# Partner rows of the rotary products: single transfers with a ring of two, or pairs with a ring of four, and another order of the first loads

## The chip, the cores and the metric

The kernel runs on one core of a Trainium2 chip. The metric is the time of one execution in microseconds (us) on the device. The engines of a core, each with its own instruction stream, are TensorE (PE in the rows, PEld for its weight loads), VectorE (DVE), ScalarE (ACT), GpSimd (POOL) and SyncE (SP, which here only issues DMAs). They meet by semaphores alone.

## What is computed

Two decoder layers over 128 sequences of 64 tokens of width 128 (8192 tokens). Layer 0 is a cross attention with 16 heads of 64, rotary positions and a layer norm. Layer 1 has a self attention and a cross attention, 16 heads of 8 each, and a feed-forward part with one shared expert and the best two of eight experts.

```python
q = rope((x @ Wq).reshape(B, Sq, 16, 64)); k = rope((ctx @ Wk)...); v = (ctx @ Wv)...
# rope: x1, x2 = x[..., 0::2], x[..., 1::2]
#       r1 = x1 * cos - x2 * sin;  r2 = x2 * cos + x1 * sin
attn = softmax(where(mask, q k^T / 8, -1e9)); x = layernorm(x + (attn v) @ Wo) * gamma + beta
h = x + mha(rmsnorm(x), rmsnorm(x), tgt_mask)            # 16 heads of 8
h = h + mha(rmsnorm(h), encoder_output, src_mask)
hn = rmsnorm(h); logits = hn @ gate_w.T; top 2 of 8, softmax of the two
out = h + shared(hn) + sum of the two chosen experts(hn), each w2 silu(w1 hn)
```

## The kernel before

The tokens are cut into 16 groups of 512 (four tiles of 128). The weights stay in SBUF. A loop over turns p from -2 to 16 works on four groups at once, one stage each: stage C projects group p+2 to q and k, stage Z does attention of layer 0 for group p+1, stage A the two attentions of layer 1 for group p, stage B the norm, the shared expert and the routing for group p-1. Turns 1 to 13 hold all four stages; the first and the last ones only some. After the loop the routed rows are fetched and go through the experts in 136 tiles, and the sums are stored.

Nothing schedules this at run time. The table `ORDER` (lines 49 to 79) lists for each engine the steps of one turn, and every engine walks its own list (`iteration` in each block), waiting on semaphores where a step needs another engine's. A step is named by kind and numbers. Those that matter here:

- LD: TensorE turns x_s and c_s (the group's rows), ScalarE copies them out. IN is SyncE's issue of these loads.
- QK-n, n from 0 to 15: one 128-column product of q (n under 8) or k, of 512 tokens. TensorE does it into one of three PSUM banks used in turn, VectorE makes cos times it (`qk` or `wide`, line 844) and sin times it (line 852). The two halves of a rotary pair lie on different partitions, so SyncE moves the sin product to the partner rows, 32 partitions at a time (four DMAs `part_m<-part_s`, line 474), and GpSimd adds it (line 536). `part_s` and `part_m` have two places each (a ring of two); in turn -2 two halves of `prob` serve as two more. VectorE's sin product of QK-n waits for GpSimd's addition of QK-(n-2).
- V-t (line 1100): the values of tile t. S-a.t: the scores of tile t, a = 0 for layer 0, 1 and 2 for the attentions of layer 1; TensorE puts mask and products into the one pair of score banks (1124, 1135, 1142), VectorE takes the maximum and subtracts it into `prob` (860, 865), ScalarE makes the exponential. SM-t: sum and reciprocal (876, 881). PT: `prob` turned, PV: times the values, ON: the result turned (1209) after VectorE's division `o`, W: the output product and VectorE's sum into h.
- RN, XN: ScalarE scales a tile of h to its norm, TensorE turns it (1204), ScalarE copies it to nT. QV, KM: the projections of layer 1 and the masked copies of its keys, on ScalarE and GpSimd (567).
- HX, HN: the same for the norm ahead of the experts (`hn`, line 753). UP, DN: shared expert; DN ends with VectorE's `acc` (977), which frees its bank. LG: 21 small VectorE operations that choose the experts (923 to 950). RK, SC: the ranks, and GpSimd's scatter of the queue.
- ST: ScalarE issues the stores of `hn` to `rows` and of `acc` to `base` in HBM. HX of the next turn writes `hn` again and waits for the landing of `rows`.
- RE: SyncE loads residual and the mask of layer 0 (three DMAs). RM: the other masks. MB: VectorE turns masks to biases, SyncE swaps their halves (`bias<-bias`), and S-0.0 of the next turn waits for that and for GpSimd's addition of QK-15.

In turn -2 only stage C runs, with the loads in front of it.

```python
ring = 4 if is_zero(ic) else 2
if n >= ring:
    after(dve, "pool_qk", ic, n - ring)
elif not is_zero(ic):
    after(dve, "pool_qk", ic - 1, n + 2 * NC0 - 2)
```

Of the kernel before, what the change touches and what calls it, by code (L numbers as in the profile page):

```python
# [140 lines left out]
def build(nc, x, ctx, m0, m1, m2, wq, wk, wv, wo, gamma, beta, norms, l1w, gw, w1, w2, cos, sin, ident,  # L141
# [24 lines left out]
    with ExitStack() as stack:  # L166
# [45 lines left out]

        def partners(n, alone):


            if alone and n % 4 >= 2:
                half = slice(n % 2 * G, n % 2 * G + G)
                return prob[:, 0, half], prob[:, 1, half]
            return part_s[:, n % 2], part_m[:, n % 2]

# [49 lines left out]
        gate, dst_f, far, past = sb("gate", [P, tiles]), sb("dst_f", [P, tiles]), sb("far", [P, tiles]), sb("past", [P, tiles])  # L270
# [5 lines left out]
        w1b = part_s[:]  # L276
# [42 lines left out]
        s_w0, s_wv, s_w1, s_w2, s_l1 = sem("load_wqk"), sem("load_wv"), sem("load_w1"), sem("load_w2"), sem("load_l1")  # L319
# [4 lines left out]
        s_move = [sem(f"partners_moved{r}") for r in range(4)]  # L324
# [99 lines left out]
        def _(sp):  # L424
            sp.dma_start(cos_s[:], cos).then_inc(s_tab, 16)
# [976 lines left out]
```

## Time and profile before

| what | value |
| --- | --- |
| median of 3 runs | 2112.31 us (2109.49 to 2116.87) |
| the profiled execution | 2118.33 us, span 2116.5 us |
| mean granted TensorE clock of it | 0.94 |
| busy in the span | TensorE 84%, VectorE 69%, ScalarE 57%, GpSimd 54% |
| turn -2 (first to second LD of TensorE) | 0 to 73.3 us |
| start of the full turns | about 224 us |
| end of the loop | about 1693 us |

The span is what lies between the first and the last instruction. Busy shares are means over parts with different limits: the loop, where TensorE works nearly all the time, the start, and the expert part behind 1712 us.

### The profile page before, as it was taken

The numbers are of one execution on the slowest core, as the hardware profiler recorded it, in microseconds if no ns is written. First come the engines' busy times: TensorE is split into PE (matmuls) and PEld (weight loads), VectorE is DVE, ScalarE is ACT, GpSimd is POOL, SyncE is SP. The second block draws the span as 40 slices with busy tenths as digits, with TensorE's granted clock in tenths as the row PEclk, the third lists the DMA queues.
The fourth block names the chain that finished last, engine by engine and source line by source line (L and its number), as shares of the span: only waits on it lengthen the run. The fifth ranks groups of instructions, "written<-read, shape, count | busy, mean of one in ns | idle before, by whom it ended". The sixth has DMA issues, their size and how long they took to land. (4 is left out here: it accounts for less than half of the span.)

```text
span 2116.5 us, 56730 instructions
## 1 busy us (share of the span) xinstructions
PE 1772.6 (84%) x21708; PEld 1254.8 (59%) x21708; DVE 1458.0 (69%) x2784; ACT 1200.4 (57%) x2609; POOL 1148.4 (54%) x1100
## 2 busy tenths in 40 slices
PE   4679898999999898989899998989887558888870
PEld 1346565666666565656566665656564357777770
DVE  3458787777878786878778696878764445655552
ACT  0347676666777675767676676667675323333330
POOL 3345364646456464646464555545442267777773
PEclk8789999999999999999999999999998779999995
DMA  4332222313132222223232312222102012222117
GB/s 128 101 79 57 55 68 57 75 48 87 43 76 52 71 57 66 67 57 68 56 77 52 82 47 70 52 66 59 48 12 83 21 46 71 68 69 70 53 52 238
DMA packets 149432, 142.99 MB, mean 68 GB/s; under 512 B 54904, under 2 KB 102656, under 8 KB 148896
## 3 DMA queue, kind: packets, MB, share of 16 engines
q1 hardware_dynamic: 117088, 108.65, 19.9%
q0 software_dynamic: 12880, 18.12, 3.1%
q10 hardware_dynamic: 19200, 12.59, 2.3%
q8 instruction: 180, 2.95, 0.7%
q14 instruction: 84, 0.69, 0.2%
HBM read 47.36 MB, written 22.17 MB: 33 GB/s over the span
## 5 line engine op out<-in xcount | busy, mean ns | idle before, releaser
L860 DVE TENSOR_REDUCE rowmax<-banks 128x16 f32<-128x1024 f32 x192 | 234.2, 1220 | 170.8 <-PE banks L1135 89.9
L665 ACT ACTIVATE prob<-prob 128x1024 f32<-128x1024 f32 x192 | 203.0, 1057 | 90.3 <-DVE prob L865 90.1
L677 ACT COPY probT<-turn 128x512 f32<-128x512 f32 x384 | 206.0, 588 | 84.6 <-PE turn L1157 83.4
L865 DVE TENSOR_TENSOR prob<-banks,rowmax 128x1024 f32<-128x1024 f32 x192 | 235.1, 1225 | 6.6
L536 POOL TENSOR_TENSOR wide<-wide,part_m 128x512 f32<-128x512 f32 x128 | 162.5, 1275 | 132.4 <-DMA part_m<-part_s 132.1
L536 POOL TENSOR_TENSOR qk<-qk,part_m 128x512 f32<-128x512 f32 x120 | 152.0, 1271 | 151.0 <-DMA part_m<-part_s 150.5
L542 POOL TENSOR_TENSOR prob<-prob,rowinv 128x1024 f32<-128x1024 f32 x64 | 121.6, 1900 | 189.2 <-DVE rowinv L881 189.1
L578 POOL DMA_INDIRECT queue<-entry,slot x128 | 129.8, 1014 | 156.7 <-DVE slot L964 128.0
L1157 PE MATMUL turn<-ident_s,prob 128*128 128x128 f32 x1536 | 202.7, 275 | 4.5 <-POOL prob L542 3.9
L1157 PEld LDWEIGHTS turn<-ident_s,prob 128*128 128x128 f32 x1536 | 173.2, 141 | 53.7 <-issue 22.5
L852 DVE TENSOR_TENSOR part_s<-banks,sin_s 128x512 f32<-128x512 f32 x248 | 169.4, 683 | 47.0 <-POOL wide L536 23.9
L658 ACT COPY v<-banks 64x512 f32<-64x512 f32 (+1 forms) x320 | 151.8, 494 | 48.1 <-PE banks L1100 45.8
L567 POOL TENSOR_SCALAR k<-kp,headmask_s 128x512 f32<-128x512 f32 x96 | 149.0, 1562 | 22.1 <-ACT kp L704 22.0
L1185 PEld LDWEIGHTS turn<-v,probT 128*64 128x64 f32 x4096 | 130.6, 138 | 51.1 <-ACT probT L677 40.1
L605 POOL DMA_INDIRECT prob<-rows,src x136 | 132.4, 973 | 46.2 <-issue 41.2
L615 POOL DMA_INDIRECT parts<-residual,dst x136 | 134.0, 985 | 41.6 <-issue 40.5
L1185 PE MATMUL turn<-v,probT 128*64 128x18 f32 x4096 | 142.5, 212 | 16.5 <-ACT probT L677 16.5
L1091 PE MATMUL banks<-xT,wq_s 128*128 128x512 f32 x256 | 130.8, 616 | 28.2 <-DVE acc L977 19.0
L1100 PE MATMUL banks<-wv_s,cT 128*128 128x512 f32 x256 | 146.3, 701 | 9.7 <-DVE part_s L852 6.9
L1326 PE MATMUL banks<-nT,part_s 128*128 128x128 f32 x1088 | 147.2, 279 | 2.7 <-ACT nT L795 1.4
L1091 PE MATMUL banks<-cT,wk_s 128*128 128x512 f32 x256 | 138.3, 628 | 11.6 <-DVE part_s L852 11.6
L795 ACT ACTIVATE nT<-turn,norms_s 128x128 f32<-128x128 f32 x136 | 49.9, 367 | 159.6 <-PE turn L1305 159.6
(161 smaller groups left out, 3867.2 us busy)
## 6 DMA issues: line engine op xcount, KB each, us to landing
part_m<-part_s SPq DMA_DIRECT2D x992, 64.0 KB, 2.0
k<-parts SPq DMA_DIRECT2D x32, 256.0 KB, 4.1
x_s<-in_x SPq DMA_DIRECT2D x16, 256.0 KB, 3.2
c_s<-in_ctx SPq DMA_DIRECT2D x16, 256.0 KB, 3.6
residual<-in_x SPq DMA_DIRECT2D x16, 256.0 KB, 4.7
m_s<-in_m SPq DMA_DIRECT2D x32, 128.0 KB, 3.6
rows<-hn ACTq DMA_DIRECT2D x16, 256.0 KB
base<-acc ACTq DMA_DIRECT2D x16, 256.0 KB
```

What stands on the lines that cost most here:

```text
L536: done(nc.gpsimd.tensor_tensor(into, into, partners(n, is_zero(ic))[1], ALU.add), "pool_qk")
L567: ins = nc.gpsimd.tensor_scalar(k1[:, :, hh], kp[:].rearrange("p (b s) -> p b s", b=B), headmask_s[:, hh:hh + 1], None, ALU.mult)
L658: ins = nc.scalar.copy(into[:, n * heads:(n + 1) * heads], src[:, :, cc])
L665: done(nc.scalar.activation(pr, pr, ACT.Exp, scale=float((D1 if a else D0) ** -0.5)), stream("act_exp", a))
L677: done(nc.scalar.copy(probT[:, 4 * half:4 * half + 4], turn[:, half, :]), stream("act_pt", a))
L852: done(nc.vector.tensor_tensor(partners(n, is_zero(ic))[0].rearrange("p (b s) -> p b s", b=B), src, tab[1], ALU.mult), "dve_sin")
L860: link(nc.vector.tensor_reduce(rowmax[:], sc, AX.X, ALU.max), "A" if a else "Z")
L865: done(nc.vector.tensor_tensor(pr, sc, rowmax[:].unsqueeze(2).to_broadcast([P, H, S]), ALU.subtract), stream("dve_sub", a))
L1091: done(nc.tensor.matmul(pj(step, 0), w[:, n % NC0], src, start=True, stop=True), "pe_qk")
L1157: ins = nc.tensor.transpose(turn[:, half, j * P:(j + 1) * P], prob[:, half_of_ring(a, t, g), jj * P:(jj + 1) * P], ident_s[:])
L1185: ins = nc.tensor.matmul(turn[b * S:(b + 1) * S, 0, j * w:(j + 1) * w], probT[:, j, b * S:(b + 1) * S], v1[:, t, b, j].rearrange("p c d -> ...
L1326: ins = nc.tensor.matmul(banks[:, j % 4, c * P:(c + 1) * P], w1b[:, j % 2, c * P:(c + 1) * P], xTe[:, j % 2], start=True, stop=True)
```

## The change

Five things. (1) The sin products move in pairs: `part_s` and `part_m` get four places, SyncE waits for the second product of a pair and moves both with four DMAs of twice the size; VectorE's product n waits for addition n-4 in all turns. `prob` is no longer borrowed. (2) SyncE's first loads are ident, x, ctx, wq, wk; the other tables are issued by ScalarE, before its first step. (3) The loads are waited for by their own semaphores (ident, wq, wk), not all tables and both weights together. (4) wv, wo, the weights of layer 1 and the gate are issued by ScalarE once wk has landed, no longer by SyncE behind QK-7. (5) All five lists of `ORDER` are new. Two small tiles of the expert part lie in other memory (`far`, `past`), which moves nothing.

```diff
     "sp": """
-    IN RM QK-0 QK-1 QK-2 QK-3 QK-4 QK-5 QK-6 QK-7 QK-8 QK-9 QK-10 QK-11 QK-12 QK-13 RE QK-14 QK-15 MB-0 MB-1
+    IN QK-0 QK-1 QK-2 RM QK-3 QK-4 QK-5 QK-6 RE QK-7 MB-0 MB-1
...
-            sp.dma_start(cos_s[:], cos).then_inc(s_tab, 16)
-            sp.dma_start(sin_s[:], sin).then_inc(s_tab, 16)
...
+            sp.dma_start(ident_s[:], ident).then_inc(s_ident, 16)
...
-                            sp.dma_start(wq_s[:], wq).then_inc(s_w0, 16)
-                            sp.dma_start(wk_s[:], wk).then_inc(s_w0, 16)
+                            sp.dma_start(wq_s[:], wq).then_inc(s_wq, 16)
+                            sp.dma_start(wk_s[:], wk).then_inc(s_wk, 16)
...
-                        n = step[1]
-                        after(sp, "dve_sin", ic, n)
-                        before, moved = partners(n, is_zero(ic))
+                        pair = step[1]
+                        after(sp, "dve_sin", ic, 2 * pair + 1)
+                        at = slice(pair % 2 * 2, pair % 2 * 2 + 2)
                         for quad in range(4):
                             to = quad ^ 1
-                            sp.dma_start(moved[32 * to:32 * to + 32], before[32 * quad:32 * quad + 32]).then_inc(s_move[n % 4], 16)
...
+                            sp.dma_start(part_m[32 * to:32 * to + 32, at], part_s[32 * quad:32 * quad + 32, at]).then_inc(s_move[pair % 2], 16)
...
-                        pool.wait_ge(s_move[n % 4], 64 * (n // 4 + 1) + ic * (64 * NC0 // 2))
+                        pool.wait_ge(s_move[n // 2 % 2], 64 * (n // 4 + 1) + ic * (64 * NC0 // 2))
...
+            act.dma_start(cos_s[:], cos).then_inc(s_tab, 16)
...
             iteration(-2, "C")
+            act.wait_ge(s_wk, 16)
+            act.dma_start(wv_s[:], wv).then_inc(s_wv, 16)
...
-                        ring = 4 if is_zero(ic) else 2
-                        if n >= ring:
-                            after(dve, "pool_qk", ic, n - ring)
+                        if n >= 4:
+                            after(dve, "pool_qk", ic, n - 4)
                         elif not is_zero(ic):
-                            after(dve, "pool_qk", ic - 1, n + 2 * NC0 - 2)
+                            after(dve, "pool_qk", ic - 1, n + 2 * NC0 - 4)
```

What the new lists do, at three places. TensorE, at the passage from one full turn to the next, before the change: ON-2.3 and W-2.3 end the turn, V-0 begins the next, then XN-1.0 and XN-1.1.

```order
L1209 MATMUL work<-ident_s,o 128x128
L1198 MATMUL work<-l1w_s,o1T 128x128
L1100 MATMUL banks<-wv_s,cT 128x512 x2
L1204 MATMUL work<-ident_s,xn 128x128 x2
L1230 MATMUL banks<-ident_s,hn 128x128 x4
L1124 MATMUL banks<-bias,ident_b 64x512 x4
L1135 MATMUL banks<-wide 64x64 x32
L1204 MATMUL work<-ident_s,xn 128x128
L1080 MATMUL banks<-ident_s,x_s 128x128 x4
```

The same place after it.

```order
L1203 MATMUL work<-ident_s,o 128x128
L1192 MATMUL work<-l1w_s,o1T 128x128
L1198 MATMUL work<-ident_s,xn 128x128
L1094 MATMUL banks<-wv_s,cT 128x512 x2
L1198 MATMUL work<-ident_s,xn 128x128
L1224 MATMUL banks<-ident_s,hn 128x128 x4
L1118 MATMUL banks<-bias,ident_b 64x512 x4
L1129 MATMUL banks<-wide 64x64 x32
L1198 MATMUL work<-ident_s,xn 128x128
L1072 MATMUL banks<-ident_s,x_s 128x128 x4
```

XN-1.0 moved from behind V-0 to ahead of it, right behind W-2.3; V-0 now lies between XN-1.0 and XN-1.1.

VectorE in the first third of a full turn, before: the last operations of LG, then DN (`acc`), QK-0, QK-1 and S-1.0 (rowmax and prob).

```order
L948 COPY entry<-route_s 128x8
L949 COPY entry<-g 128x4
L950 TENSOR_TENSOR entry<-e,g 128x4
L977 SCALAR_TENSOR_TENSOR acc<-banks,h 128x512
L844 TENSOR_TENSOR qk<-banks,cos_s 128x512
L852 TENSOR_TENSOR part_s<-banks,sin_s 128x512
L844 TENSOR_TENSOR qk<-banks,cos_s 128x512
L852 TENSOR_TENSOR part_s<-banks,sin_s 128x512
L860 TENSOR_REDUCE rowmax<-banks 128x16
L865 TENSOR_TENSOR prob<-banks,rowmax 128x1024
```

After, first the start of LG, with what stands ahead of it:

```order
L837 TENSOR_TENSOR qk<-banks,cos_s 128x512
L844 TENSOR_TENSOR part_s<-banks,sin_s 128x512
L837 TENSOR_TENSOR qk<-banks,cos_s 128x512
L844 TENSOR_TENSOR part_s<-banks,sin_s 128x512
L837 TENSOR_TENSOR qk<-banks,cos_s 128x512
L844 TENSOR_TENSOR part_s<-banks,sin_s 128x512
L915 COPY lg<-banks 128x32
L918 TENSOR_REDUCE top<-lg 128x4
L919 TENSOR_TENSOR eq<-lg,top 128x32
```

and its end, with what follows:

```order
L941 COPY entry<-g 128x4
L942 TENSOR_TENSOR entry<-e,g 128x4
L852 TENSOR_REDUCE rowmax<-banks 128x16
L857 TENSOR_TENSOR prob<-banks,rowmax 128x1024
L969 SCALAR_TENSOR_TENSOR acc<-banks,h 128x512
L837 TENSOR_TENSOR qk<-banks,cos_s 128x512
L844 TENSOR_TENSOR part_s<-banks,sin_s 128x512
L852 TENSOR_REDUCE rowmax<-banks 128x16
L857 TENSOR_TENSOR prob<-banks,rowmax 128x1024
```

QK-0, QK-1 and now QK-2 stand ahead of LG, S-1.0 right behind it, and `acc` behind S-1.0.

ScalarE at the end of a full turn, before: the stores of ST, S-2.2 (prob), and so on to ON-2.3, the squares of LN-3 and W-2.3 and the two RN (`xn`); HX (`hn`) is the next row.

```order
L770 DMA rows<-hn 128x4x128
L772 DMA base<-acc 128x4x128
L665 ACTIVATE prob<-prob 128x1024
L741 COPY o1T<-work 128x128
L677 COPY probT<-turn 128x512 x2
L665 ACTIVATE prob<-prob 128x1024
L741 COPY o1T<-work 128x128
L677 COPY probT<-turn 128x512 x2
L731 ACTIVATE square,meansq<-h 128x129 x3
L741 COPY o1T<-work 128x128
L731 ACTIVATE square,meansq<-h 128x129 x2
L747 ACTIVATE xn<-h,rstd 128x128 x2
```

After: W-2.2's square, ST, ON-2.3, LN-3 and W-2.3, two RN, HX, and XN-1.0's copy.

```order
L710 ACTIVATE square,meansq<-h 128x129
L749 DMA rows<-hn 128x4x128
L751 DMA base<-acc 128x4x128
L720 COPY o1T<-work 128x128
L710 ACTIVATE square,meansq<-h 128x129 x2
L726 ACTIVATE xn<-h,rstd 128x128 x2
L732 ACTIVATE hn<-h,rstd 128x128 x4
L672 ACTIVATE nT<-work,norms_s 128x128
L726 ACTIVATE xn<-h,rstd 128x128
L637 COPY v<-banks 64x512 x4
```

The stores moved down past S-2.2, ON-2.1, PT-2.2, S-2.3, ON-2.2 and PT-2.3, to four steps ahead of the RN and HX. XN-1.0's copy (nT) stays right behind HX. Further on in the lists, TensorE's DN-0, DN-1 and RK stand behind more products than before (QK-0 to QK-5 are done ahead of V-1), QK-9 stands ahead of W-1.3, and GpSimd's SC-0 stands behind QK-0.

## Rows read from the trace of the kernel before

**Rows 1.** Timeline of the first 75 us: start, duration, engine, what, count [idle before, releaser].

```profile
4.49 0.43 SPq L441 DMA_DIRECT2D x_s<-in_x  x1
...
10.52 1.09 PE L1080 MATMUL banks<-ident_s,x_s 128*128 128x128 f32 x4 [10.52 <-DMA x_s<-in_x]
...
17.23 5.05 SPq L474 DMA_DIRECT2D part_m<-part_s  x8
...
21.36 1.27 POOL L536 TENSOR_TENSOR qk<-qk,part_m 128x512 f32<-128x512 f32 x1 [18.84 <-DMA part_m<-part_s]
...
46.50 2.49 POOL L536 TENSOR_TENSOR qk<-qk,part_m 128x512 f32<-128x512 f32 x2 [6.26 <-DMA part_m<-part_s]
...
62.36 1.24 SPq L467 DMA_DIRECT2D bias<-bias  x2
...
73.25 1.11 PE L1080 MATMUL banks<-ident_s,x_s 128*128 128x128 f32 x4 [5.75 <-DMA x_s<-in_x]
```

**Rows 2.** Stretches: length, busy time of PE, PEld, DVE, ACT, POOL, clock, DMA, GB/s.

```profile
0.00:73.30 73.30, 28.82 (x113) 12.41 (x113) 23.41 (x36) 4.77 (x7) 22.00 (x26) 0.78 0.50 138
330.00:1310.00 980.00, 903.24 (x12120) 606.61 (x12120) 770.14 (x1461) 665.47 (x1459) 534.96 (x500) 0.97 0.27 63
528.90:623.70 94.80, 88.11 (x1214) 59.73 (x1213) 77.83 (x147) 66.93 (x148) 53.54 (x50) 1.00 0.26 64
```

**Rows 3.** Groups of TensorE's matmuls, 330 to 1310 us: busy, mean ns | idle before.

```profile
L1091 PE MATMUL banks<-xT,wq_s 128*128 128x512 f32 x160 | 79.6, 600 | 14.6 <-DVE acc L977 14.6
...
L1198 PE MATMUL work<-l1w_s,o1T 128*128 128x128 f32 x160 | 34.6, 300 | 8.9 <-ACT o1T L741 8.9
L1204 PE MATMUL work<-ident_s,xn 128*128 128x128 f32 x80 | 25.8, 322 | 12.2 <-ACT nT L693 12.2
L1209 PE MATMUL work<-ident_s,o 128*128 128x128 f32 x80 | 25.3, 317 | 22.8 <-DVE o L915 22.1
...
L1080 PE MATMUL banks<-ident_s,c_s 128*128 128x128 f32 x40 | 6.8, 297 | 3.0 <-DMA c_s<-in_ctx 3.0
```

**Rows 4.** Timeline of the end of turn 8, 1003 to 1010 us.

```profile
1006.48 1.25 POOL L536 TENSOR_TENSOR qk<-qk,part_m 128x512 f32<-128x512 f32 x1 [5.16 <-DMA part_m<-part_s]
...
1007.77 0.69 DVE L852 TENSOR_TENSOR part_s<-banks,sin_s 128x512 f32<-128x512 f32 x1 [2.58 <-POOL qk L536]
...
1009.10 0.45 PE L1209 MATMUL work<-ident_s,o 128*128 128x128 f32 x1 [3.13 <-DVE o L915]
```

**Rows 5.** Timeline of the passage from turn 14 to turn 15, which has no V.

```profile
1586.70 0.30 PE L1209 MATMUL work<-ident_s,o 128*128 128x128 f32 x1 [0.77 <-DVE o L915]
...
1589.11 0.45 PE L1204 MATMUL work<-ident_s,xn 128*128 128x128 f32 x1 [1.20 <-ACT xn L747]
...
1589.33 1.28 ACT L753 ACTIVATE hn<-h,rstd 128x128 f32<-128x128 f32 x4
```

**Rows 6.** DMA issues by kind: count, KB each, median us from issue to landing.

```profile
out_y<-k ACTq DMA_DIRECT2D x16, 256.0 KB, 4.2
...
queue<-in_pads SPq DMA_DIRECT2D x1, 528.0 KB, 6.7
```

**Rows 7.** Groups of turn -1, 66 to 136 us.

```profile
L1100 PE MATMUL banks<-wv_s,cT 128*128 128x512 f32 x16 | 9.7, 739 | 6.9 <-DVE part_s L852 6.9
```

**Rows 8.** Timeline of the first third of turn 9, 1022 to 1042 us.

```profile
1024.97 0.96 PE L1236 MATMUL banks<-gw_s,hn3T 128*128 128x8 f32 x8
...
1025.96 0.19 DVE L923 COPY lg<-banks 128x32 f32<-128x32 f32 x1 [0.32 <-PE banks L1236]
...
1027.60 4.65 POOL L567 TENSOR_SCALAR k<-kp,headmask_s 128x512 f32<-128x512 f32 x3
...
1032.88 0.16 DVE L950 TENSOR_TENSOR entry<-e,g 128x4 f32<-128x4 f32 x1
...
1037.00 0.30 PEld L1100 LDWEIGHTS banks<-wv_s,cT 128*128 128x128 f32 x2
...
1038.91 0.41 PE L1124 MATMUL banks<-bias,ident_b 64*64 64x512 bf16 x4
```

More of the change, by code:

```diff
@@ L211, in build @@
         k1 = sb("k1", [P, B, H // 2, S])
[L213 to L219, printed above, removed]
         k1_flat = k1[:].rearrange("p b h s -> p (b h s)")
@@ L269, in build @@
         lists = prob[:].rearrange("p n (s f) -> p n s f", f=2)[:, :, 0:P]
-        gate, dst_f, far, past = sb("gate", [P, tiles]), sb("dst_f", [P, tiles]), sb("far", [P, tiles]), sb("past", [P, tiles])
+        gate, dst_f = sb("gate", [P, tiles]), sb("dst_f", [P, tiles])
+        far, past = (m[:].bitcast(F32).rearrange("p t s -> p (t s)")[:, 0:tiles] for m in (m1_s, m2_s))
         dst, src = sb("dst", [P, tiles], I32), sb("src", [P, tiles], I32)
@@ L323, in build @@
         s_swap0, s_swap1 = sem("bias0_swapped"), sem("bias12_swapped")
-        s_move = [sem(f"partners_moved{r}") for r in range(4)]
+        s_move = [sem(f"partners_moved{r}") for r in range(2)]
         s_out = [sem(f"stored{r}") for r in range(4)]
@@ L533, in iteration @@
                         n = step[1]
-                        pool.wait_ge(s_move[n % 4], 64 * (n // 4 + 1) + ic * (64 * NC0 // 2))
+                        pool.wait_ge(s_move[n // 2 % 2], 64 * (n // 4 + 1) + ic * (64 * NC0 // 2))
                         into = qk2[ic % 2][:, n]
-                        done(nc.gpsimd.tensor_tensor(into, into, partners(n, is_zero(ic))[1], ALU.add), "pool_qk")
+                        done(nc.gpsimd.tensor_tensor(into, into, part_m[:, n % 4], ALU.add), "pool_qk")
                     elif kind == "PT" and step[1] == 0:
@@ L1023, in _ @@
             made(nc.vector.tensor_copy(dst_f[:], work[:, 256:256 + tiles]))
-            made(nc.vector.tensor_scalar(far[:], dst_f[:], float(tokens), -float(tokens), ALU.is_ge, ALU.mult))
-            made(nc.vector.tensor_scalar(past[:], dst_f[:], 2.0 * tokens, -float(tokens), ALU.is_ge, ALU.mult))
-            made(nc.vector.tensor_tensor(far[:], far[:], past[:], ALU.add))
-            nc.vector.tensor_tensor(src[:], dst_f[:], far[:], ALU.add)
+            made(nc.vector.tensor_scalar(far, dst_f[:], float(tokens), -float(tokens), ALU.is_ge, ALU.mult))
+            made(nc.vector.tensor_scalar(past, dst_f[:], 2.0 * tokens, -float(tokens), ALU.is_ge, ALU.mult))
+            made(nc.vector.tensor_tensor(far, far, past, ALU.add))
+            nc.vector.tensor_tensor(src[:], dst_f[:], far, ALU.add)
             nc.vector.tensor_copy(dst[:], dst_f[:]).then_inc(s_table, 1)
@@ L1088, in iteration @@
                             if is_zero(ic):
-                                pe.wait_ge(s_w0, 32)
+                                pe.wait_ge(s_wq, 16)
+                        if n == NC0 and is_zero(ic):
+                            pe.wait_ge(s_wk, 16)
                         w, src = (wq_s, xT[:]) if n < NC0 else (wk_s, cT[:, ic % 3])
```

69 lines of the change are left out of this document (34 added, 35 removed).

## The prediction, made before the changed kernel ran

> **What bounds the kernel now.** I read the stretches first. The steps between two loads of a group (980 us for ten turns of the loop) keep TensorE busy for 903 us, VectorE for 770, so a turn is 98.0 us of which TensorE idles 7.7 [rows 2]. The first 73.3 us hold only 28.8 us of TensorE's work [rows 2]. So two questions decide: what the start waits for, and what ends TensorE's 7.7 us of idle time in each turn.
>
> The start: TensorE waits for x_s until 10.52, though its issue stands at 4.49 behind eight tables. Then SyncE issues the partner rows of two products in 5.05 us, that is 0.63 a transfer, four transfers a product: 2.5 us each for sixteen products, while GpSimd's addition takes 1.27. The first addition starts 4.13 after the first issue. One landing is later than the rhythm (6.26 of idle before 46.50), and the swap of the mask follows at 62.36, the second group's x_s at 73.25 [rows 1].
>
> The turns: TensorE's idle time by group of its matmuls, over ten turns, is 22.8 before ON, 14.6 before the products (it waits for `acc`), 12.2 before XN, 8.9 before W of layer 1, 3.0 for c_s [rows 3]. The wait before ON is one step, ON-2.3, and the timeline shows where it comes from: GpSimd idles 5.16 for the partner rows of QK-13, VectorE's QK-15 then waits 2.58 for that addition, as the ring has two places, and ON-2.3 waits 3.13 for VectorE's `o` [rows 4]. Where no QK stands in the way the same wait is 0.77 [rows 5].
>
> **The change at the start.** x_s and c_s are issued right behind the identity: 3.3 us earlier (seven issues of 0.47). It landed 6.0 after its issue; with fewer ahead of it this falls too, by at most the difference to a usual load. I take 4.5 in all (3.3 to 6). The first move now needs two products, one more VectorE step of about 1.3 (two operations of 0.69 that overlap a little): it is issued at about 14.0 instead of 17.23.
>
> Then the pairs. Nothing in the trace moves 128 KB within SBUF. Lower bound: issue and landing stay those of 64 KB, 0.63 an issue and 4.13 from the first issue to the addition; upper: both scale with size, 1.27 an issue [rows 1]. I take the lower one: a 256 KB load from HBM costs 0.43 to issue (the x_s row), so an issue does not grow with bytes. A pair then costs 2.5 us of SyncE, as one product did. The next limit is the ring: the second sin product of a pair waits for the second addition of the pair two before it, so two pairs take 4.1 (issue to landing) + 2 x 1.27 + 0.7 = 7.4 us. From the first pair's issue to the end of the eighth's: 3 x 7.4 for pair 6, 2.5 for its issue, 2.1 for the three loads of RE between, 2.5 for pair 7, 0.7 for the mask: 30.0, against 45.1 before (17.23 to 62.36). The big weights (1.5 MB) now follow wk and meet the first pair instead of the tenth product; the 6.26 shows what such a meeting costs, of which about 1.3 is rhythm; a ring of four hides half, I take 2.5. So the mask swap, and with it the second x_s, comes 3.2 + 15.1 - 2.5 = 15.8 us earlier (12 to 19).
>
> In turn -1 the same ring held VectorE, and TensorE waited 6.9 us for a sin product ahead of V-0 of the next turn [rows 7]. Most of this goes: 4 us (0 to 6.9). **Start: -20 us (-13 to -25).**
>
> **The change in a turn**, for each of 13 full turns (1 to 13), by the rows of the orders shown above.
> - ON-2.3: with a ring of four, QK-15 no longer waits for QK-13's rows: 2.28 to 0.77, -1.5 [rows 3, 5]. It can't gain more; it gains 1.0 if VectorE is late otherwise.
> - XN-1.0 now stands ahead of V-0, right behind W-2.3. It needs VectorE's addition, ScalarE's square and RN-1.0. Where this order already occurs (turn 15 has no V) TensorE waits 1.20 [rows 5]: +1.2.
> - The next two XN: 1.2 together before [rows 3]. Before the change V-0 covers ScalarE's RN and HX (1.28 us, [rows 5]). Now ScalarE does HX ahead of XN-1.0's copy, and HX waits for the last store of `rows`, which ST issues just ahead of ON-2.3 instead of two score steps earlier. From TensorE's ON-2.3 to HX it is 2.6 us (1586.70 to 1589.33), and the issue stands some 1.3 ahead of that: about 4 us for the landing [rows 5]. A 256 KB store to HBM takes 4.2 to land; ours is followed at once by a second one, and the nearest row for 512 KB written is 6.7 [rows 6]. At 4.2 nothing is lost; at 6.7 HX is 2.7 late, of which about 1 us lies under V-0. I take the middle, +0.4 (-0.5 to +1.7).
> - QK-2's wait for `acc` (1.45) goes: between DN-1 and the product that needs its bank now stands other work. -1.45 [rows 3].
> - VectorE now does three products ahead of LG. Its chain for LG is 7.1 us (1025.96 to 1033.04), 6.8 without its own wait; LG's matmuls start at 1024.97. New: QK-0 ready at about 1026.1, three products of 1.2 to 1.3, LG, S-1.0 of 2.5: `prob` of S-1.0 is done at 1039.1. TensorE wants S-1.1 at 1038.9 less the lost 1.45, less V-1 (1.98) and RK (0.3) which moved behind it, plus two more products (two matmuls of 0.60 that overlap, 0.9 each, [rows 3]): 1037.0. It waits 2.0 (1.2 to 2.6) [rows 8]. S-1.0 comes 3.5 earlier and meets GpSimd's KM-1, done at 1032.25: +0.3. Sum +2.3.
> - W-1.3 has QK-9 ahead of it, so its 0.45 goes (half of the 8.9 of rows 3, the other half, W-2.3, stays): -0.45.
> - c_s: TensorE comes to it later: -0.3 [rows 3].
> The sum is +0.2 a turn (-1.3 to +1.6), 13 turns: **+3 us (-17 to +21)**. That the additions of GpSimd wait for whole pairs costs nothing: S-0.0 needs QK-15's at about 4.5 us into the next turn, and sin 15, four issues and a landing end some 1.5 us ahead of the two additions that it still needs; without that cover it is up to 0.8. The turns after 13 and the expert part have the same work: 0.
>
> Sum: 2118.3 (the profiled execution, with a span of 2116.5) - 20 + 3 = 2101. That execution was 6 us above the median of its three runs, so for the median 2112.3 - 17 = **2095**.
>
> **A rule against the row.** The row of the 256 KB store says 4.2 us [rows 6]. The Trainium skill, *DMA: Bandwidth & Descriptors*, in its section on the anatomy of one DMA, fits 2.0 us plus bytes over 436 GB/s, 2.6 us for such a store, and adds that the receipt "can cause a surprisingly long delay especially when the write target is HBM". By its formula the third item would be -0.5 and the turn -0.7; by its warning it would be at the upper end. The trace sides with the warning (4.2 against 2.6).
>
> **Rivals.**
> - *The turns gain too.* The turn from 528.9 to 623.7 ran at the full clock throughout (1.00, 2.4 GHz) in 94.8 us, the mean is 98.0 at 0.97 [rows 2]. If the shorter ON wait keeps it up, 13 turns gain up to 3.2 each, half of it likely: -20 more, 2075. Against it: the idle time only moves over the boundary (XN-1.0). Chance 0.22.
> - *The doubled transfers cost double.* Issue 1.27: the start stays bound by SyncE and gains only the early loads: -5, 2110. Against it the issue of x_s. 0.08.
> - *VectorE becomes the bound*: LG holds S-1.0 and all that follows, S-1.1's wait of 3.3 instead of 2.0: 13 x 1.3 = +17, 2112, no change. 0.13.
> - *The stores (the other side).* HX waits on `rows` each turn. The start's 20 are eaten once the turn loses over 1.5 us beyond my +0.2; at a landing of 8 us HX is 4 late, 3 uncovered, 13 x 2.6 = +34: 2129. For it: two stores at once, at the same time as pair 7, RE and the swaps on the same DMA engines. Against: 4.2 [rows 6]. 0.12.
> - Forecast: 0.45, its own range 2085 to 2105.
>
> **How the numbers follow.** A change within 0.3% (6 us: 2106 to 2119) is what a measurement of this kernel can't tell from none. Faster: 0.45 + 0.22 + parts of the next two, 0.10: 0.77. Same: 0.14. Slower: 0.09, the larger part of the stores. The range of 8 in 10 reaches from the first rival to the edge of no change: 2072 to 2113.
>
> **What would show it.** TensorE's second LD at about 57 instead of 73.3, SyncE's issue of a pair in 2.5 us, turn 0's LD about 20 us earlier. In a turn: ON before W-2.3 waits 0.8, the first XN 1.2 for ScalarE's `xn`, S-1.1 2 us for VectorE's `prob`, none for `acc`. A ScalarE `hn` that idles for a DMA means the store. I am wrong if issues of pairs take over 0.7 us, if GpSimd's additions gate S-0.0, or if the clock in the turns differs from 0.97.

## The result and the profile after

| kernel | median | runs | ratio to before, 95% interval |
| --- | --- | --- | --- |
| before | 2120.21 us (2109.49 to 2131.8) | 20 | |
| changed | 2109.28 us (2104.25 to 2114.26) | 20 | 0.9946, 0.993 to 0.9961 |
| changed, second time, another chip | 2105.94 us (2101.93 to 2114.7) | 9 | 0.9973, 0.9954 to 0.9992 |

The change makes the kernel 0.3 to 0.5% faster: 11 and 8 us between the medians, where I had forecast 17. The profiled execution took 2114.26 us (span 2112.1, clock 0.925), the slowest of its 20; against the profiled one of before that is only 4. So I compare parts of the spans, and medians apart.

| part of the span | before | after | difference |
| --- | --- | --- | --- |
| to the LD of turn 1 | 231.1 | 211.7 | -19.4 |
| from there to the LD of turn 13 | 1179.8 | 1185.7 | +5.9 |
| from there to the last RK (turn 16) | 277.2 | 285.6 | +8.4 |
| the rest | 428.4 | 429.1 | +0.7 |

The start gained what was forecast, and in this pair of executions three quarters of it were given back in the loop. First the start, in the timeline of the changed kernel's first 57 us (start, duration, engine, what [idle before, releaser]), beside [rows 1]:

```profile
1.18 0.42 SPq L426 DMA_DIRECT2D x_s<-in_x  x1
...
4.53 1.08 PE L1072 MATMUL banks<-ident_s,x_s 128*128 128x128 f32 x4 [4.53 <-DMA x_s<-in_x]
...
13.91 27.46 SPq L459 DMA_DIRECT2D part_m<-part_s  x28
...
19.29 4.92 POOL L515 TENSOR_TENSOR qk<-qk,part_m 128x512 f32<-128x512 f32 x4 [16.76 <-DMA part_m<-part_s]
...
46.85 1.16 SPq L452 DMA_DIRECT2D bias<-bias  x2
...
56.00 1.11 PE L1072 MATMUL banks<-ident_s,x_s 128*128 128x128 f32 x4 [2.31 <-DMA x_s<-in_x]
```

The first move is issued at 13.91 (forecast 14.0), the swap of the mask at 46.85 instead of 62.36, 15.5 earlier (forecast 15.8), the second LD at 56.00 (about 57).

Then ten turns, from the LD of turn 2 to that of turn 12, as a stretch and as groups of TensorE's matmuls (busy, mean ns | idle before, releaser), beside [rows 2] and [rows 3]:

```profile
310.90:1298.60 987.70, 917.97 (x12122) 614.60 (x12122) 789.08 (x1461) 663.07 (x1461) 534.38 (x500) 0.95 0.26 63
```

```profile
L1085 PE MATMUL banks<-xT,wq_s 128*128 128x512 f32 x160 | 82.6, 611 | 0.0
...
L1118 PE MATMUL banks<-bias,ident_b 64*64 64x512 bf16 x480 | 50.7, 411 | 24.7 <-DVE prob L857 23.2 <-POOL qk L515 0.2
...
L1192 PE MATMUL work<-l1w_s,o1T 128*128 128x128 f32 x160 | 35.4, 305 | 6.9 <-ACT o1T L720 6.9
...
L1198 PE MATMUL work<-ident_s,xn 128*128 128x128 f32 x81 | 26.9, 333 | 16.7 <-ACT xn L726 12.0 <-ACT nT L672 4.6
...
L1203 PE MATMUL work<-ident_s,o 128*128 128x128 f32 x80 | 24.8, 310 | 7.7 <-DVE o L907 7.7
```

Ahead of ON the idle time fell from 22.8 to 7.7 and ahead of the products from 14.6 to 0, as forecast. W lost 2.0. XN gained 4.5 where I had forecast 16: the 12.0 ahead of XN-1.0 are there, but the two XN behind it wait 4.7 instead of 12.2, and I had expected them to wait 4 longer. The score steps (L1118, the mask of S), for which my sum had some 20 at S-1.1, went from 2.6 to 24.7, nearly all of it for VectorE's `prob`, but 19.7 of it stand at another step, S-2.2, which my sum did not have. The granted clock of the ten turns is 0.95 instead of 0.97. VectorE's busy time rose from 770 to 789 us for the same 1461 operations.

The changed list of VectorE has the layer norm steps LN (L893 and L895) in other places: LN-0 and LN-1 together right behind W-0.1 and ahead of S-2.0, LN-2 behind QK-12; before, LN-0 stood there alone, and LN-1 and LN-2 stood behind QK-11. These are the same two groups of LN in ten turns of the kernel before:

```profile
L901 DVE SCALAR_TENSOR_TENSOR h<-h,moments,gamma_s 128x128 f32<-128x128 f32 x40 | 15.8, 395 | 0.0
...
L903 DVE SCALAR_TENSOR_TENSOR h<-h,rstd,beta_s 128x128 f32<-128x128 f32 x40 | 14.2, 354 | 1.4
```

In the changed kernel one of them takes 1078 and 575 ns in the mean (nine turns, the lines stand below). The timeline of turn 8 shows where this comes from and what it leads to:

```profile
961.22 1.89 POOL L521 TENSOR_TENSOR prob<-prob,rowinv 128x1024 f32<-128x1024 f32 x1
...
961.58 1.68 DVE L893 SCALAR_TENSOR_TENSOR h<-h,moments,gamma_s 128x128 f32<-128x128 f32 x1
...
963.66 1.27 POOL L515 TENSOR_TENSOR qk<-qk,part_m 128x512 f32<-128x512 f32 x1
...
963.72 1.36 DVE L893 SCALAR_TENSOR_TENSOR h<-h,moments,gamma_s 128x128 f32<-128x128 f32 x1
...
969.38 2.55 POOL L515 TENSOR_TENSOR qk<-qk,part_m 128x512 f32<-128x512 f32 x2
...
969.92 0.89 DVE L893 SCALAR_TENSOR_TENSOR h<-h,moments,gamma_s 128x128 f32<-128x128 f32 x1
...
970.84 1.24 DVE L895 SCALAR_TENSOR_TENSOR h<-h,rstd,beta_s 128x128 f32<-128x128 f32 x1
...
974.53 0.41 PE L1118 MATMUL banks<-bias,ident_b 64*64 64x512 bf16 x4 [1.96 <-DVE prob L857]
```

Each stretched operation ends 0.15 us behind the end of one of GpSimd's: 961.58 + 1.68 = 963.26 beside 963.11, 963.72 + 1.36 = 965.08 beside 964.93, 969.92 + 0.89 = 970.81 behind the first of the two additions (2.55 us together from 969.38), 970.84 + 1.24 = 972.08 beside 971.93. LN-0, LN-1 and LN-2 take 5.8 us a turn, 3.7 more than where GpSimd idles (0.7 each) and 3.5 more than before the change. `prob` of S-2.1 is late by this, and TensorE waits 1.96 to 1.97 ahead of S-2.2, in every one of the 13 turns.

### The profile page after: what moved, and what is told of

It is laid out like the page before. It is cut to its first block and busy times, and to the rows that moved or that the text cites. A ratio compares the mean times of both kernels' runs of the same rounds, so it can differ in the third digit from the quotient of the medians.

```text
span 2112.1 us, 56234 instructions
## 1 busy us (share of the span) xinstructions
PE 1806.9 (86%) x21708; PEld 1272.9 (60%) x21708; DVE 1484.5 (70%) x2784; ACT 1196.2 (57%) x2609; POOL 1147.6 (54%) x1100
## 5 line engine op out<-in xcount | busy, mean ns | idle before, releaser
L1151 PEld LDWEIGHTS turn<-ident_s,prob 128*128 128x128 f32 x1536 | 179.1, 146 | 74.5 <-ACT prob L644 40.1
L1151 PE MATMUL turn<-ident_s,prob 128*128 128x128 f32 x1536 | 212.3, 283 | 8.4 <-POOL prob L521 6.4
L515 POOL TENSOR_TENSOR qk<-qk,part_m 128x512 f32<-128x512 f32 x128 | 161.1, 1274 | 76.9 <-DMA part_m<-part_s 76.6
L844 DVE TENSOR_TENSOR part_s<-banks,sin_s 128x512 f32<-128x512 f32 x256 | 173.9, 679 | 6.1 <-POOL qk L515 5.5
L1094 PE MATMUL banks<-wv_s,cT 128*128 128x512 f32 x256 | 150.6, 718 | 2.5 <-DVE part_s L844 2.5
L531 POOL TENSOR_TENSOR rstd<-meansq,halves 128x1 f32<-128x1 f32 x128 | 71.1, 555 | 139.7 <-ACT square L710 139.5
L1085 PE MATMUL banks<-xT,wq_s 128*128 128x512 f32 x256 | 137.8, 638 | 8.9 <-DVE part_s L844 5.9
L1136 PE MATMUL banks<-k,q 64*64 64x512 f32 x1024 | 142.0, 629 | 0.0
```

Of the source, the lines that this page charges most:

```text
L515: done(nc.gpsimd.tensor_tensor(into, into, part_m[:, n % 4], ALU.add), "pool_qk")
L844: done(nc.vector.tensor_tensor(part_s[:, n % 4].rearrange("p (b s) -> p b s", b=B), src, tab[1], ALU.mult), "dve_sin")
L1094: ins = nc.tensor.matmul(pj(step, n), cT[:, iz % 3, t * P:(t + 1) * P], wv_s[:, half * 512:(half + 1) * 512], start=True, stop=True)
L1151: ins = nc.tensor.transpose(turn[:, half, j * P:(j + 1) * P], prob[:, half_of_ring(a, t, g), jj * P:(jj + 1) * P], ident_s[:])
```

## The experiments

I state the theory that came out of this: **the new step lists put LN beside GpSimd's additions; a VectorE operation of that kind waits for GpSimd's to end; the wait that follows at S-2.2 costs 2 us a turn itself, and the clock falls behind it.** Rivals: LN is long for another reason (transfers, ScalarE, its place); or the wait is a symptom and would move elsewhere; or pairs themselves are the cost.

**LN moved** (the changed kernel, VectorE's list alone):

```diff
-    W-0.1 LN-0 LN-1 S-2.0 W-0.2 QK-12 LN-2 S-2.1 PV-2.0
+    W-0.1 S-2.0 LN-0 LN-1 W-0.2 QK-12 S-2.1 LN-2 PV-2.0
```

> The changed kernel with two edits in VectorE's list alone: LN-0 and LN-1 behind S-2.0 instead of ahead of it (GpSimd idles there, from 70.4 to 74.3 in the turn), LN-2 behind S-2.1. Theory: LN is long (2.03, 1.75, 2.16 against 0.73 before) because GpSimd works at the same time, and that holds up S-2.1, for which TensorE waits 1.97 ahead of S-2.2. Then LN-0 and LN-1 take about 0.75 each, S-2.1 starts at 75.5 instead of 77.5 on VectorE, the wait ahead of S-2.2 falls to 0.2 or less, and with it the first of the two stretches at half clock: a turn gains 1.8 to 3, 13 turns 23 to 39, ratio to the changed kernel 0.982 to 0.989. First rival: LN's length has another cause that moves with it (ScalarE or the transfers): LN stays at 1.7 or more. Second rival: the wait only moves on, to S-2.3, W-2.2 or ON-2.3, and the turn stays at 98.8 within 0.5.

Measured: 2062.6 us median of 6, ratio to before 0.9693 (0.966 to 0.9727); a turn takes 95.0 us. The groups of LN from 305 to 1250 us, first of the changed kernel, then of this one:

```profile
L893 DVE SCALAR_TENSOR_TENSOR h<-h,moments,gamma_s 128x128 f32<-128x128 f32 x36 | 38.8, 1078 | 0.7
...
L895 DVE SCALAR_TENSOR_TENSOR h<-h,rstd,beta_s 128x128 f32<-128x128 f32 x36 | 20.7, 575 | 1.3
```

```profile
L893 DVE SCALAR_TENSOR_TENSOR h<-h,moments,gamma_s 128x128 f32<-128x128 f32 x40 | 14.7, 367 | 0.0
...
L895 DVE SCALAR_TENSOR_TENSOR h<-h,rstd,beta_s 128x128 f32<-128x128 f32 x40 | 14.1, 352 | 1.4
```

The same operations fall from 1078 and 575 ns to 367 and 352, S-2.2's wait is 0 in every turn, and ten turns show the clock of before again:

```profile
305.20:1254.50 949.30, 901.76 (x12121) 604.75 (x12120) 748.47 (x1461) 664.91 (x1461) 533.80 (x500) 0.97 0.28 65
```

A turn gained 3.8 us, more than the 3 that I had given as the most. The ledger of a mean turn, over the twelve turns between the LDs of turns 1 and 13:

| us a turn | before | changed | LN moved |
| --- | --- | --- | --- |
| turn | 98.3 | 98.8 | 95.0 |
| TensorE idle | 7.9 | 6.9 | 4.9 |
| time at 1.2 GHz | 5.4 | 9.7 | 5.7 |
| of it with TensorE busy | 4.7 | 8.3 | 4.7 |
| turn less idle, less half of the line above | 88.1 | 87.7 | 87.8 |

The last line is the same within 0.4 us: the work did not change. The changed kernel idles 1.0 less than before and pays 1.8 more for the clock. The clock fell twice in 11 of the 13 turns, once for 3.4 us right behind S-2.2's wait and once, mostly for 6.8 us, at the turn's passage. Without that wait only the second of the two is left.

**Short additions** (the changed kernel; GpSimd's additions of the products 9, 10 and 11 leave out all columns but the first, and SC-3 stands behind W-0.3):

```diff
+                        if n in (9, 10, 11):
+                            into, moved = into[:, 0:1], moved[:, 0:1]
```

> The changed kernel in which GpSimd's additions of the products 9, 10 and 11 cover only the first column (the rest of those three additions is left out), and SC-3 stands behind W-0.3 in GpSimd's list, so that GpSimd does next to nothing beside LN-2, while KM-2, PT-0.3 and QK-8 still stand beside LN-0 and LN-1, and every transfer is still made. Theory (GpSimd's work beside an operation with two inputs in SBUF stretches it): LN-2 falls from 2.16 to 0.8 or less, LN-0 and LN-1 stay at 2.0 and 1.75, and S-2.2's wait falls from 1.97 to about 0.6. Rival (the transfers or ScalarE stretch it): LN-2 stays at 2 us.

Measured: 2067.63 us median of 4, ratio 0.9713 (0.967 to 0.9757), a turn 95.6. Its timeline in turn 8:

```profile
938.91 1.89 POOL L524 TENSOR_TENSOR prob<-prob,rowinv 128x1024 f32<-128x1024 f32 x1
...
939.27 1.68 DVE L896 SCALAR_TENSOR_TENSOR h<-h,moments,gamma_s 128x128 f32<-128x128 f32 x1
...
941.41 1.36 DVE L896 SCALAR_TENSOR_TENSOR h<-h,moments,gamma_s 128x128 f32<-128x128 f32 x1
...
947.07 0.47 POOL L518 TENSOR_TENSOR qk<-qk,part_m 128x1 f32<-128x1 f32 x3
...
947.61 0.34 DVE L896 SCALAR_TENSOR_TENSOR h<-h,moments,gamma_s 128x128 f32<-128x128 f32 x1
...
950.78 0.41 PE L1121 MATMUL banks<-bias,ident_b 64*64 64x512 bf16 x4 [0.53 <-DVE prob L860]
```

LN-0 and LN-1 still take 1.96 and 1.71 in the mean, LN-2 fell from 2.13 to 0.69, and S-2.2 waits 0.53 in 12 of the 13 turns, against an expected 0.6. All transfers and all of ScalarE's work are still there, so these two rivals fall.

**Spare operations** (LN moved, and one operation of GpSimd that nobody uses, started with LN-0; its kind changes with the turn):

```diff
+                        if n == 8 and 1 <= p <= groups - 3 and p % 5:
+                            after(pool, "dve_sub1", ia, tile(2, 0))
+                            if p % 5 == 1:
+                                nc.gpsimd.tensor_tensor(kp[:], one, one, ALU.add)
...
+                            elif p % 5 == 3:
+                                nc.gpsimd.memset(kp[:], 0.0)
```

> The version with LN moved, in which GpSimd, in the turns 1 to 13, does one more operation of 128x512 f32 that nobody uses, released by VectorE's S-2.0 so that it starts with LN-0: an addition of two inputs in the turns 1, 6, 11, a multiplication by a scalar per partition in 2, 7, 12, a memset in 3, 8, 13, a copy in 4 and 9, nothing in 5 and 10. Theory: the cause of LN's length is GpSimd's operation alone, whatever else stands there: in the turns 1, 6 and 11 LN-0 takes 1.3 to 1.6 us instead of 0.69 and ends with the addition; in 5 and 10 it stays at 0.69. KM's multiplication was beside LN-0 of the kernel before, which took 0.89: so in 2, 7 and 12 it takes 0.7 to 1.0. The memset reads nothing and I expect 0.69; of the copy I expect the same as of the multiplication. Rival: LN was long by its old place behind W-0.1, and no turn shows over 0.8.

Measured: one execution of 2060.05 us. The timelines of the turns 6 (addition), 7 (multiplication), 8 (memset) and 9 (copy); the operation released here stands between LN-0's first and second:

```profile
752.10 1.04 POOL L523 TENSOR_TENSOR kp<-wq_s 128x512 f32<-128x512 f32 x1 [1.47 <-DVE prob L871]
...
752.22 1.06 DVE L909 SCALAR_TENSOR_TENSOR h<-h,rstd,beta_s 128x128 f32<-128x128 f32 x1
...
847.04 1.57 POOL L525 TENSOR_SCALAR kp<-wq_s,headmask_s 128x512 f32<-128x512 f32 x1 [1.64 <-DVE prob L871]
...
847.14 0.73 DVE L909 SCALAR_TENSOR_TENSOR h<-h,rstd,beta_s 128x128 f32<-128x128 f32 x1
...
941.68 0.52 POOL L527 MEMSET kp<- 128x512 f32 x1 [1.45 <-DVE prob L871]
...
941.83 0.35 DVE L909 SCALAR_TENSOR_TENSOR h<-h,rstd,beta_s 128x128 f32<-128x128 f32 x1
...
1036.24 0.61 POOL L529 COPY kp<-wq_s 128x512 f32<-128x512 f32 x1 [1.59 <-DVE prob L871]
...
1036.38 0.62 DVE L909 SCALAR_TENSOR_TENSOR h<-h,rstd,beta_s 128x128 f32<-128x128 f32 x1
```

All turns of a kind agree within 0.01 us. Beside an addition the VectorE operation of 0.35 takes 1.06 and ends 0.15 behind it; beside a copy 0.62; beside the multiplication 0.73, though that goes on for 0.74 more; beside a memset, which reads nothing, 0.35. LN-0 in all: 1.40 beside the addition, 0.97 beside the copy, 1.07 beside the multiplication, 0.69 beside the memset or nothing. The expectation for the addition and the memset was met; the multiplication cost slightly more than the 0.7 to 1.0 expected, and the copy slightly less than the multiplication. In turns 5 and 10, which have no spare operation, LN-0 takes 0.69.

**Loads alone** (the kernel before with the first loads of the changed one, no pairs, old lists):

```diff
-            sp.dma_start(cos_s[:], cos).then_inc(s_tab, 16)
...
+            sp.dma_start(ident_s[:], ident).then_inc(s_ident, 16)
...
+            act.dma_start(cos_s[:], cos).then_inc(s_tab, 16)
```

> The kernel before with only the early and split loads: x_s behind the identity, tables and the weights of layer 0's V on ScalarE's queue, one wait for each load; single moves, the old step lists. By the prediction's terms the first LD starts 5 to 6 us earlier (4.5 instead of 10.5), but SyncE stays the bound of the first products at 2.5 us a product, so that the second LD starts at about 69 instead of 73.3 and the whole ends 4 to 5 us earlier (ratio 0.998). Rival: the big weights behind wk meet the first moves and take 2.5 or more of it, ratio 0.999 to 1. Other rival: SyncE's issues were not the bound of the start and the early loads alone give all of the 17 us that the second LD came earlier; then the ratio is 0.992.

Measured: ratio 0.9946 (0.992 to 0.9972), where 0.998 was expected; a turn takes 98.8. The second LD:

```profile
64.75 1.11 PE L1081 MATMUL banks<-ident_s,x_s 128*128 128x128 f32 x4 [4.96 <-DMA x_s<-in_x]
```

8.5 earlier than before instead of 4 to 5. The first LD is 5.7 earlier (4.79), and the idle 6.26 ahead of an addition in [rows 1] is gone in this run, which has the issues of the big weights no longer in SyncE's queue between two products; GpSimd's additions idle 1.27 between each other from 26 us on, with one wait of 3.31. Pairs with the ring of four and the new lists bring the other 8.7 (56.00). I had split it 4.5 and 11.3; the sum was nearly right, the parts were not.

**Pairs, old lists** (the changed kernel with the lists of before):

> The changed kernel (pairs, rings of four, early loads) with the step lists of before on ScalarE, VectorE, GpSimd and TensorE; SyncE's list is the old one with pairs in the places of their second products. Theory: the gain of the ring and the loss in the turns are separate things, and the loss comes from the new lists (LN beside GpSimd's work, XN-1.0 at once behind W-2.3). Then the start keeps its 17 to 19 us, ON-2.3 waits 0.8 instead of 2.3, XN-1.0 and S-2.2 wait as little as before, a turn takes 96.5 to 97 instead of 98.3, and the ratio to before is 0.981 to 0.984, to the changed kernel 0.987. Rival: with whole pairs the additions of QK-12 and QK-13 come later by a step of VectorE and the landing of 128 KB, W-0.3's power on GpSimd stands behind them, and with it LN-3 and S-0.3 or W-2.3 of the turn's end; then a wait of 1 us or more stands at LN-3 or QK-15, a turn takes 98.3 or more, and the ratio is 0.991 or above.

Measured: 2195.73 us, ratio 1.0321 (1.0282 to 1.0359), a turn 105.0. My theory was wrong for this kernel; the rival held, and at another place than it named. The timeline of turn 9:

```profile
1107.30 0.25 DVE L873 RECIPROCAL rowinv<-rowsum 128x16 f32<-128x16 f32 x1
...
1111.36 1.26 POOL L515 TENSOR_TENSOR wide<-wide,part_m 128x512 f32<-128x512 f32 x1 [4.98 <-DMA part_m<-part_s]
...
1112.58 1.90 POOL L521 TENSOR_TENSOR prob<-prob,rowinv 128x1024 f32<-128x1024 f32 x1
...
1114.54 1.76 PE L1151 MATMUL turn<-ident_s,prob 128*128 128x128 f32 x7 [4.09 <-POOL prob L521]
```

GpSimd's list has QK-4 ahead of PT-0.1. PT-0.1 could start at 1107.5, but QK-4's addition waits for the sin product of QK-5, four issues and a landing. The new lists have VectorE make the products much earlier in the turn (QK-5 ahead of W-0.0 instead of behind S-0.1). So such lists are needed for the pairs, and it is they that brought LN beside GpSimd.

**Single moves, ring of four**, once with the lists of before and once with the new lists and LN moved:

```diff
-                        pair = step[1]
-                        after(sp, "dve_sin", ic, 2 * pair + 1)
+                        n = step[1]
+                        after(sp, "dve_sin", ic, n)
```

> Early loads, rings of four places, but partner rows moved one product at a time (four transfers each, sixteen products), and the step lists of before. It differs from the run with pairs in the old order only by single moves. Theory: that run's 105 us a turn came from additions that wait for the second product of a pair while PT-0.1 and W of layer 1 stand behind them on GpSimd; with single moves that is gone, ON-2.3 still waits only 0.8, so a turn takes 96.5 to 97.2 instead of 98.3, the second LD comes at 64.7 as with the early loads alone, and the ratio to before is 0.984 to 0.989. Rival: the loss came from the ring or the loads, and a turn takes over 100 us here too, ratio over 1.0.

> The version with LN moved, with single moves in place of pairs (rings of four stay). Theory: with the new lists every addition comes late enough that pairs and singles cost the same in a turn (95.2 us), and pairs give only what they give at the start, where SyncE is the bound: the second LD comes at 64.7 instead of 56.5, the whole is 8 us longer than with pairs, ratio to before about 0.973. Rival: twice as many transfers on SyncE, or the longer packets of the pairs, do matter in a turn: then it differs from 95.2 by over 0.5 either way.

Measured: with the old lists ratio 0.9996 (0.9972 to 1.002), a turn 97.8; with the new ones 0.9799 (0.9759 to 0.9838), 2073.12 us, a turn 95.4. The first missed its expectation of 96.5 to 97.2. ON's wait fell as expected, but two other waits took its place, ahead of XN (12.2 before) and for x_s (2.8 before), in groups of ten turns:

```profile
L1197 PE MATMUL work<-ident_s,xn 128*128 128x128 f32 x80 | 25.8, 322 | 16.5 <-ACT nT L671 15.5 <-ACT xn L725 1.0
...
L1202 PE MATMUL work<-ident_s,o 128*128 128x128 f32 x80 | 24.7, 308 | 8.3 <-DVE o L906 7.7
...
L1071 PE MATMUL banks<-ident_s,x_s 128*128 128x128 f32 x41 | 9.2, 359 | 8.6 <-DMA x_s<-in_x 8.6
```

That it is far from 105 shows that pairs, not ring or loads, were the cost in the run before. The second shows that with the new lists pairs and singles differ by 0.4 us a turn at most (95.4 and 95.0), within what two executions of one kernel differ (98.8 and 98.2 for the changed one). At the start they differ by 8.3 us at the second LD, as expected, but by 14.5 at the LD of turn 1 (223.6 and 209.1): turns -1 and 0 lose too. I had expected 8 in all and a ratio of 0.973, which lies outside the measured interval. So pairs pay at the start, and for longer than I had thought.

**V-0 first again** (LN moved; V-0 ahead of XN-1.0 on TensorE and ScalarE, as before the change):

```diff
-    XN-1.0 V-0 XN-1.1 HN S-0.0
+    V-0 XN-1.0 XN-1.1 HN S-0.0
```

> The version with LN moved, and V-0 ahead of XN-1.0 again (on TensorE and ScalarE), as before the change. Theory: the 1.20 ahead of XN-1.0 goes, as V-0 needs nothing of the turn's end; HX and V-0's copy then make XN-1.1 and XN-1.2 wait 1.3 together instead of 0.5, so the turn gains 0.4, and the stretch at half clock at the turn's passage gets shorter by the idle time that is gone: 0.4 to 1.5 a turn, ratio to the version with LN moved 0.990 to 0.998. Rival: the waits only change places and the turn stays within 0.3.

Measured: 2067.48 us, ratio 0.9775 (0.9743 to 0.9808), a turn 96.0. I had expected a gain over LN moved, and a turn is 1.0 longer than the 95.0 there; both the theory and its rival missed. The run with six head groups below, on the same chip, took 2058.27. XN-1.0 waits 0 as expected, but S-0.0 waits for GpSimd's addition of QK-15. The group of S from 304 to 1350 us (eleven turns), which has 7.5 us of idle time in LN moved:

```profile
L1118 PE MATMUL banks<-bias,ident_b 64*64 64x512 bf16 x524 | 54.5, 404 | 22.9 <-POOL wide L515 10.5 <-POOL qk L515 6.2 <-DVE prob L857 4.9
```

**Six head groups of KM on ScalarE** (LN moved, `KM_ACT = 6`), and on top of it **another passage** (ScalarE's XN-1.1 ahead of V-0, TensorE's XN-1.2 ahead of S-0.0):

> The version with LN moved, and six of the eight head groups of KM on ScalarE instead of five, so two on GpSimd (3.1 us instead of 4.65 for each KM). Theory: LG's chain on VectorE is as long as GpSimd's KM-1 lies beside it; now 2.6 us of KM-1 lie beside it and it takes 5.4 us, then 1.1 and about 4.9; S-1.1's wait (0.1 to 0.5) goes, and TensorE's wait ahead of S-1.0 (0.13) too; ScalarE's V-3 and PT-0.3 come 0.6 later. A turn gains 0.3 to 0.6, ratio to the version with LN moved 0.994 to 0.998. Rival: ScalarE is late with PT-0.0, V-3 or PT-0.3 instead and a turn loses 0.5 to 1.

> LN moved, six head groups of KM on ScalarE, and at the passage of the turn ScalarE's copy XN-1.1 ahead of V-0's and XN-1.2 ahead of S-0.0 on TensorE. Theory: XN-1.2 (which waits 0.2 to 0.9 for ScalarE's nT) goes into the time in which S-0.0 waits 0.2 to 0.6 for GpSimd's addition of QK-15; a turn gains 0.3 to 0.6 and takes 94.3 instead of 94.8, in all 4 to 8 us, 2052 beside the 2058 before it; ratio to before 0.969 to 0.972. Rival: LD then waits for V-0's copy by the same amount and the turn stays.

Measured: 2058.27 us, ratio 0.9735 (0.9702 to 0.9769), a turn 94.8; and 2059.12 us, ratio 0.9734 (0.9715 to 0.9753), a turn 95.1. With six head groups a gain of 0.3 to 0.6 a turn was expected. LG's chain took 5.3 instead of 5.5 in the median turn (7.1 before the change), and the wait at S-1.1 did not go (0.2). Both runs are the same as LN moved within what can be told. In the second the rival came true: LD takes over the wait that XN-1.2 lost, 4.9 us in ten turns:

```profile
L1072 PE MATMUL banks<-ident_s,x_s 128*128 128x128 f32 x40 | 6.3, 280 | 4.9 <-ACT v L637 4.8
```

**The changed kernel once more**, on the chip of the run above:

> The changed kernel once more, unedited, beside the next kernel on one chip, so that the two can be compared there. Expected: ratio to before 0.993 to 0.996 as at first, a turn of 98.8, S-2.2 waiting 1.97 in every turn and two stretches at half clock in nearly every turn; against the next one 2.5% longer. If the difference of the two is under 1.5%, the gain of moving LN was partly that of a chip.

Measured: 2105.94 us, ratio 0.9973 (0.9954 to 0.9992), just above what was expected. S-2.2 waits 1.96 to 1.98 in every turn, as expected, but the clock fell behind that wait in only 6 of the 13 turns, the time at 1.2 GHz is 8.2 us a turn instead of 9.7, and a turn takes 98.2 instead of 98.8. So the +5.9 of the second line of the table above is within what two executions of the changed kernel differ: here the same twelve turns took 1178.7 us, against 1179.8 before the change.

On one chip, 2105.94 to 2059.12 is 2.2% (2.5% was expected): the gain from LN's place is not that of a chip. LN moved, alone or with these two edits, beats both kernels by 2 to 3%.

## Why the prediction was right or wrong

- **Start, -20: right in the sum.** -19.4 measured. An issue of 128 KB takes 0.6, as one of 64 KB; the doubled cost is refuted. The ring's rhythm was right too: once the first pairs are through, two pairs take 7.5 to 7.6 us, against 7.4. Early loads and the rest were split wrongly (4.5 and 11.3 against 8.5 and 8.7), and that the two errors largely cancel is luck.
- **ON-2.3, -1.5: right** (0.77 in every turn, in every kernel with a ring of four). **XN-1.0, +1.2: right** in size, but it is no price: with V-0 ahead, S-0.0 waits 1.3 to 2.5 in 11 of 13 turns for the additions. The prediction had costed this cover ("up to 0.8") and undersized it. **QK-2, W-1.3, c_s: right** (0.0 of 14.6; W-1.3 waits 0 and all of the 6.9 stands at W-2.3; 0).
- **The stores, +0.4: wrong size.** `rows` landed 3.7 us after its issue, and ScalarE's HX idled 0.08 ahead of itself; so that rival is refuted. The XN behind XN-1.0 wait 0.47 a turn instead of 1.2, which is -0.75 and outside the range of the item (-0.5 to +1.7).
- **S-1.1, +2.0: wrong size.** It waits 0.1 to 0.6, mostly 0.5. I took LG's chain at its length of before, 6.8. But part of that length was a wait of the kind found here, and the trace of before had it, in the stretch that I used; its timeline has

```profile
1025.72 1.90 POOL L542 TENSOR_TENSOR prob<-prob,rowinv 128x1024 f32<-128x1024 f32 x1 [10.62 <-DVE rowinv L881]
...
1026.41 1.26 DVE L927 TENSOR_TENSOR eq<-lg,top 128x32 f32<-128x32 f32 x1
...
1030.13 0.19 DVE L927 TENSOR_TENSOR eq<-lg,top 128x32 f32<-128x32 f32 x1
```

  One operation with 0.19 and with 1.26, the long one up to the end of GpSimd's PT-0.0 at 1027.62. Moved behind it, the chain takes 5.7 (median of 13 turns, 7.1 before).
- **What failed: the sum of a turn, "+0.2".** Its items were those where TensorE already waited and those of the places shown in the orders. LN-0 to LN-2 changed their place on VectorE too, and the sum has no term for them: they were taken to cost what they cost before, 2.3 us a turn (LN-1 and LN-2 0.7 each, where GpSimd idled, and LN-0 0.9 beside GpSimd's KM). They cost 5.8, S-2.2 waits 2 us a turn, and the clock goes to 0.95. Taking them out from beside GpSimd gives 3.8 us a turn back. This is not the rival in which VectorE becomes the bound by LG's place: S-1.0 waits 0.1. VectorE is late, but elsewhere and for another reason.
- **Luck in the turn.** The twelve turns of the table took 0.5 more each, near +0.2, but not by the items: S-1.1 and the XN together came out some 3 us a turn better than forecast, S-2.2's wait of 2.0 and the clock's 1.8 worse. In idle time alone the turn did better than forecast (-1.0 against +0.2). I had written that I would be wrong if the clock differed from 0.97, and had no price for it but as a gain.
- **The turns after 13, "0": wrong**, +5.2 in turns 14 and 15 (91.0 and 86.2 against 88.5 and 83.5). The other 3.2 of the table's third line are turn 13's, so that the 13 full turns together are +9.1 in this pair, against the +3 of the forecast. Turn 15 has the clock at 0.76 instead of 0.81, turn 14 waits 1.75 for `prob` of GpSimd's PT-0.0. With LN moved they take 90.1 and 83.8, so nearly all of turn 15's loss is gone and 1.6 of turn 14's stays. Why the clock in turn 15 recovers with LN moved is open: that turn has no LN.
- **The sum.** Forecast -17, medians -11 and -8: start right, loop +14 in the profiled pair instead of +3. The changed kernel's profiled execution was its slowest of 20, so the loop's share in the medians is smaller.

The mechanism is one that the Trainium skill states: *SBUF — State Buffer*, section "SBUF: two separate sides", says that VectorE and GpSimd share one pair of SBUF ports as an exclusive lock, and that a VectorE operation with two SBUF inputs is held by a GpSimd operation that reads SBUF. The traces agree: additions, multiplication and copy held LN's operation, memset did not, and VectorE's `prob`, `rowmax` and `o`, which take an input from PSUM, kept 1.22, 1.22 and 0.29 us beside GpSimd's additions. That it is a port is what the Trainium skill says; the traces show only which operations hold which. The same section of the Trainium skill has the lock held for the whole instruction. Beside the multiplication of 1.57 us the operation was done after 0.73, so here the measurement does not bear it out. Asked of every moved step, the rule would have pointed at LN. From the rows above, my estimate of its price is up to 1.3 us (1.68 less 0.35) for each operation of LN beside an addition.

## What to carry to other kernels

When a change moves steps, look on both VectorE and GpSimd at what each moved operation will stand beside, not only at who waits for whom. In the profile, a group whose longest instances end together with another engine's operation points to something that the two engines share, and its mean is no price. And a freed wait is worth only what comes after it: in this kernel the larger gain (2.2% on one chip, two edits in VectorE's list with two more that changed nothing measurable) stood behind a change that alone brought 0.3 to 0.5%.

## What the runs showed of the hardware

- A VectorE operation from SBUF to SBUF with two inputs, of 0.19 to 0.35 us, lasted until the end of GpSimd's operation beside it, or up to 0.15 us longer: 1.06 to 1.68 us beside additions and products of two inputs of 1.04 to 1.90 us. GpSimd's scatter (`DMA_INDIRECT`, 2.3 us with its issues) beside LN-2 in LN moved cost nothing: 0.69.
- Moves of 128 KB within SBUF were issued in about 0.6 us each, as moves of 64 KB.
- TensorE's clock fell to 1.2 GHz right behind an added wait of 1.97 us in 11 of 13 turns of one execution and in 6 of 13 of another; a wait of 0.53 at the same place (short additions) left it up in every turn. The time at 1.2 GHz was 9.7 and 8.2 us a turn, against 3.4 with the short additions.
